# One-hots with the edges innermost, picks by one product and one sum, and three message products on ScalarE

**Trace summary.** One profiled execution on the slowest core, in us unless ns is written; L12 is line 12 of the kernel. 1 busy time (PEld: TensorE's weight loads), 2 busy tenths in 40 slices (PEclk: granted clock), 3 DMA queues, 4 the chain that ended last, 5 costly groups with the idle time before them and its releaser, 6 DMA issues. The chain is left out here.

```text
span 10686.7 us, 219506 instructions
## 1 busy us (share of the span) xinstructions
PE 7578.6 (71%) x59621; PEld 5573.7 (52%) x59621; DVE 7037.2 (66%) x17925; ACT 2352.4 (22%) x6625; POOL 7058.2 (66%) x7472
## 2 busy tenths in 40 slices
PE   1677775999899995699945554875555685555487
PEld 1677775666444443466633333773333574333377
DVE  9899996777799996777733336863333883333686
ACT  0111111001122220001112222422222342222242
POOL 0677775677566660077747775977777795777597
PEclk9755555999555557799967777987777897777798
DMA  0110111111222221011123331003333002333100
GB/s 6 10 11 10 10 10 44 29 29 29 56 73 74 72 64 52 5 29 28 27 66 89 89 87 41 27 21 92 89 89 79 20 26 55 89 87 89 44 26 21
DMA packets 892203, 506.00 MB, mean 47 GB/s; under 512 B 601959, under 2 KB 837537, under 8 KB 891136
## 3 DMA queue, kind: packets, MB, share of 16 engines
q1 hardware_dynamic: 714658, 421.91, 14.2%
q0 software_dynamic: 170336, 83.53, 5.3%
q10 hardware_dynamic: 7166, 0.08, 0.2%
HBM read 437.13 MB, written 66.85 MB: 47 GB/s over the span
## 5 line engine op out<-in xcount | busy, mean ns | idle before, releaser
L1496 POOL DMA_INDIRECT xs<-node_table,idx x2448 | 2369.1, 968 | 1072.9 <-issue 776.5
L1158 POOL DMA_INDIRECT xs<-node_table,idx x1224 | 1237.4, 1011 | 1009.5 <-ACT idx L1168 603.9
L1558 DVE SCALAR_TENSOR_TENSOR act_z<-z,act_z 128x1024 f32<-128x1024 f32 x612 | 721.0, 1220 | 1762.5 <-ACT act_z L1524 1760.1
L1789 POOL TENSOR_TENSOR peak<-alpha,xs_again 128x256 f32<-128x256 f32 x2142 | 1520.4, 745 | 222.1 <-ACT alpha L1810 216.3
L1603 PE MATMUL xt<-ident,xs 128*32 128x128 f32 x4896 | 538.8, 390 | 1529.1 <-DMA xs<-node_table,idx 1320.1
L1854 PE MATMUL acc<-peak 128*128 128x128 f32 x9792 | 1318.4, 287 | 215.4 <-DVE sums L1876 209.8
L1854 PEld LDWEIGHTS acc<-peak 128*128 128x128 f32 x9792 | 1196.8, 192 | 332.7 <-DVE sums L1876 293.0
L1603 PEld LDWEIGHTS xt<-ident,xs 128*32 128x32 f32 x4896 | 418.2, 155 | 1775.6 <-issue 1540.2
L530 POOL DMA_INDIRECT records_by_destination<-recd_in,row_in x800 | 1071.4, 1339 | 367.9 <-issue 229.4
L973 POOL DMA_INDIRECT messages_by_source<-m_msgs,m_rows x816 | 785.5, 963 | 499.9 <-issue 313.1
L1876 DVE TENSOR_TENSOR sums<-sums,acc 128x256 f32 x2448 | 889.1, 414 | 249.6 <-PE acc L1854 246.6
(11 more groups left out here) (267 smaller groups left out, 12843.1 us busy)
## 6 DMA issues: line engine op xcount, KB each, us to landing
locb<-loc_rows SPq DMA_DIRECT2D x306, 512.0 KB
xs<-node_table,idx POOLq DMA_INDIRECT x3672
m_locb<-loc_rows SPq DMA_DIRECT2D x102, 512.0 KB
xwin<-node_table SPq DMA_DIRECT2D x2448, 16.0 KB
gathered<-xs SPq DMA_DIRECT2D x306, 128.0 KB
xs_again<-gathered SPq DMA_DIRECT2D x306, 128.0 KB, 2.1
srcb<-src_rows SPq DMA_DIRECT2D x408, 64.0 KB, 2.8
c_sent_in<-messages_by_source SPq DMA_DIRECT2D x4, 3366.0 KB, 21.7
```

Source lines behind the costliest of these rows:

```text
L1158: pool.indirect_dma_start(out=xs[:, h, D * u:D * u + D], out_offset=None, in_=htab, in_offset=bass.IndirectOffsetOnAxis(ap=idx[:, h, u:u + ...
L1496: pool.indirect_dma_start(out=xs[:, h, D * u:D * u + D], out_offset=None, in_=htab, in_offset=bass.IndirectOffsetOnAxis(ap=idx[:, h, u:u + ...
L1789: pool.tensor_tensor(W[:, h, v, :].rearrange("p (k f) -> p k f", f=D), alpha[:, h, at:at + HEADS].unsqueeze(2).to_broadcast([P, HEADS, D]) ...
```

**Timings so far.**

| what | value |
|---|---|
| runs | 10685.1, 10690.22, 10693.19 us |
| profiled execution, own time / span | 10688.55 / 10686.7 us |
| busy over the span: TensorE, VectorE, ScalarE, GpSimd | 71%, 66%, 22%, 66% |
| counting, 22 to 300 us: VectorE, TensorE busy; granted clock | 274.40, 52.87 us; 1.00 |
| sort, 330 to 1778 us: VectorE, TensorE, GpSimd busy; granted clock | 1326.29, 1106.13, 1079.10 us; 0.56 |
| sort, VectorE idle before the picks (L411), on TensorE's `found` | 82.5 us |
| messages, 2760 to 3950 us: VectorE, TensorE, GpSimd, ScalarE busy; granted clock | 1099.87, 1174.94, 750.58, 296.45 us; 0.50 |

**Reference program.**

```
E = concat over 100000 edges (src, dst), dst sorted at input; N = 3125 nodes, D = 32
x = x + W0-layer:   segment_sum(h[src]*out_norm, dst) * in_norm @ W + b     # degrees: counts of src and of dst
x = x + L1-layer:   mats = (edge_attr_16 @ kernel + bias).reshape(E, 32, 32)
                    segment_sum(einsum('eij,ej->ei', mats, h[dst]), src)
x = x + plain:      segment_sum(h[src], dst)
x = x + three GATv2 layers with 8 heads, softmax over the edges of each dst
```

**Modification.** The one-hots are stored with the 16 columns innermost instead of the 128 (or 26) bins, and the comparison runs in that order; TensorE reads them with a step of 16 elements. The eight picks of a group become one product and one sum over 26. In the message loop VectorE multiplies 13 of the 17 terms; ScalarE writes the other four instead of one, from a `yb` that is four times as wide. `TERMS` is 13, `REST` is 4.

```diff
-            iota_b = sb(st, "iota_b", [P, P], BF16)
+            iota_b = sb(st, "iota_b", [P, P, SCAT], BF16)
...
-            one_lo = sb(st, "one_lo", [NP5, 2, 2, SCAT, P], BF16)
-            one_hi = sb(st, "one_hi", [NP5, 2, 2, SCAT, NHI], BF16)
+            one_lo = sb(st, "one_lo", [NP5, 2, 2, P, SCAT], BF16)
+            one_hi = sb(st, "one_hi", [NP5, 2, 2, NHI, SCAT], BF16)
...
                     dve.tensor_tensor(
-                        one_lo[:, h, k, :, :],
-                        iota_b[0:NP5, :].unsqueeze(1).to_broadcast([NP5, SCAT, P]),
-                        lo_b[:, k, bass.ds(col, SCAT)].unsqueeze(2).to_broadcast([NP5, SCAT, P]),
+                        one_lo[:, h, k, :, :], iota_b[0:NP5, :, :],
+                        lo_b[:, k, bass.ds(col, SCAT)].unsqueeze(1).to_broadcast([NP5, P, SCAT]),
                         ALU.is_equal)
...
-                                    last = pe.matmul(hist[:, k, 0:NHI], one_lo[:, h, k, u, :], one_hi[:, h, k, u, :],
+                                    last = pe.matmul(hist[:, k, 0:NHI], one_lo[:, h, k, :, u], one_hi[:, h, k, :, u],
...
-                        for w in range(GC):
-                            u = GC * v + w
-                            for k in range(2):
-                                at = NHI * (2 * w + k)
-                                last = dve.scalar_tensor_tensor(
-                                    picked[:, v % 2, k, w, :], found[:, at:at + NHI], 1.0, one_hi[:, h, k, u, :],
-                                    ALU.mult, ALU.mult, accum_out=place[:, h, k, u:u + 1])
-                        last.then_inc(col_ranked, 1)
+                        cols = slice(GC * v, GC * v + GC)
+                        dve.tensor_tensor(
+                            picked[:, v % 2, :, :, :], found[:, 0:2 * GC * NHI].rearrange("p (w k n) -> p w k n", w=GC, k=2),
+                            one_hi[:, h, :, :, cols].rearrange("p k n w -> p w k n"), ALU.mult).then_inc(col_picked, 1)
+                        dve.wait_ge(col_picked, group(i, h, v) + 1)
+                        dve.reduce_sum(place[:, h, :, cols].rearrange("p k w -> p w k"), picked[:, v % 2, :, :, :], AX_X
+                                       ).then_inc(col_ranked, 1)
...
                                 last = pe.transpose(turned[:, v % 2, k, TSTEP * w:TSTEP * w + NP5],
-                                                    one_lo[:, h, k, u, :], ident_b[0:NP5, 0:NP5])
+                                                    one_lo[:, h, k, :, u], ident_b[0:NP5, 0:NP5])
...
-                                last = pe.matmul(count[:, NHI * k:NHI * k + NHI], one_lo[:, h, k, GC * v + w, :],
-                                                 one_hi[:, h, k, GC * v + w, :], start=False,
+                                last = pe.matmul(count[:, NHI * k:NHI * k + NHI], one_lo[:, h, k, :, GC * v + w],
+                                                 one_hi[:, h, k, :, GC * v + w], start=False,
...
-                                pe.matmul(yb[:, q, 0:P], ht_sb[:, h, P * q:P * q + P],
-                                          kb[:, :, :].rearrange("p u i -> p (u i)"), start=True, stop=True)
+                                pe.matmul(yb[:, q, 0:REST * P], ht_sb[:, h, P * q:P * q + P],
+                                          kb[:, :, :, :].rearrange("p r u i -> p (r u i)"), start=True, stop=True)
                             pe.wait_ge(weighed, tile + 1)
-                            pe.matmul(y[:, u, :], ht_sb[rows_of, h, P * q:P * q + P],
+                            pe.matmul(y[:, u, 0:D * TERMS], ht_sb[rows_of, h, P * q:P * q + P],
...
-                            act.activation(prod[:, v % 2, :, EA],
-                                           yb[:, v // STRIPS, D * (v % STRIPS):D * (v % STRIPS) + D], ACT.Copy,
-                                           scale=recs[:, h, v, FREAL:FREAL + 1]).then_inc(biased, 1)
+                            for r in range(REST):
+                                at = D * (STRIPS * r + v % STRIPS)
+                                done = act.activation(prod[:, v % 2, :, TERMS + r], yb[:, v // STRIPS, at:at + D], ACT.Copy,
+                                                      scale=recs[:, h, v, FEA + TERMS + r:FEA + TERMS + r + 1])
+                            done.then_inc(biased, 1)
...
-                            prod[:, v % 2, :, 0:EA], y[:, v % STRIPS, :].rearrange("p (i k) -> p i k", k=EA),
-                            recs[:, h, v, FEA:FEA + EA].unsqueeze(1).to_broadcast([P, D, EA]),
+                            prod[:, v % 2, :, 0:TERMS], y[:, v % STRIPS, 0:D * TERMS].rearrange("p (i k) -> p i k", k=TERMS),
+                            recs[:, h, v, FEA:FEA + TERMS].unsqueeze(1).to_broadcast([P, D, TERMS]),
                             ALU.mult).then_inc(weighed, 1)
```

More of the change, by code:

```diff
@@ L47 @@
 NF = EA + 1
+TERMS = 13
+REST = NF - TERMS
 MSG = D + 1
@@ L187, in build @@
             same_key = sb(st, "same_key", [NP5, 2, 2, GC, GC * NP5], BF16)
-            picked = sb(st, "picked", [NP5, 2, 2, GC, NHI])
+            picked = sb(st, "picked", [NP5, 2, GC, 2, NHI])
             rank = sb(st, "rank", [NP5, 2, 2, SCAT])
@@ L212, in build @@
             col_ranked = sem("col_ranked")
+            col_picked = sem("col_picked")
             row_chain = sem("row_chain")
@@ L252, in one_hots @@
                     dve.tensor_tensor(
-                        one_lo[:, h, k, :, :],
-                        iota_b[0:NP5, :].unsqueeze(1).to_broadcast([NP5, SCAT, P]),
-                        lo_b[:, k, bass.ds(col, SCAT)].unsqueeze(2).to_broadcast([NP5, SCAT, P]),
+                        one_lo[:, h, k, :, :], iota_b[0:NP5, :, :],
+                        lo_b[:, k, bass.ds(col, SCAT)].unsqueeze(1).to_broadcast([NP5, P, SCAT]),
                         ALU.is_equal)
                     last = dve.tensor_tensor(
-                        one_hi[:, h, k, :, :],
-                        iota_b[0:NP5, 0:NHI].unsqueeze(1).to_broadcast([NP5, SCAT, NHI]),
-                        hi_b[:, k, bass.ds(col, SCAT)].unsqueeze(2).to_broadcast([NP5, SCAT, NHI]),
+                        one_hi[:, h, k, :, :], iota_b[0:NP5, 0:NHI, :],
+                        hi_b[:, k, bass.ds(col, SCAT)].unsqueeze(1).to_broadcast([NP5, NHI, SCAT]),
                         ALU.is_equal)
@@ L287, in _ @@
                     dve.wait_ge(loads.sem, 16 * 9)
-                    link(dve, dve.tensor_copy(iota_b[:, :], iota[:, :]))
+                    link(dve, dve.tensor_copy(iota_b[:, :, :], iota[:, :].unsqueeze(2).to_broadcast([P, P, SCAT])))
                     link(dve, dve.tensor_copy(ident_b[:, :], ident[:, :]))
@@ L668, in build @@
         k1 = sb(rec_stack, "k1", [D, NF, D])
-        kr = sb(rec_stack, "kr", [P, D, EA])
-        kb = sb(rec_stack, "kb", [P, STRIPS, D])
+        kr = sb(rec_stack, "kr", [P, D, TERMS])
+        kb = sb(rec_stack, "kb", [P, REST, STRIPS, D])
         sums = sb(rec_stack, "sums", [D, 2, WIN])
@@ L695, in _ @@
                         dve.wait_ge(turned_k, 1)
-                        link(dve, dve.tensor_copy(kr[:, :, :], kt_ps[:, 0, :].rearrange("p (k i) -> p i k", i=D)))
-                        link(dve, dve.memset(kb[:, :, :], 0.0))
+                        link(dve, dve.tensor_copy(kr[:, :, :], kt_ps[:, 0, 0:D * TERMS].rearrange("p (k i) -> p i k", i=D)))
+                        link(dve, dve.memset(kb[:, :, :, :], 0.0))
                         for u in range(STRIPS):
                             strip = slice(D * u, D * u + D)
-                            link(dve, dve.tensor_copy(kb[strip, u, :], kt_ps[strip, 1, 0:D]))
+                            for r in range(REST):
+                                bank, at = divmod(TERMS + r, EA)
+                                link(dve, dve.tensor_copy(kb[strip, r, u, :], kt_ps[strip, bank, D * at:D * at + D]))
                     else:
```

**Effect.** Faster: a run takes 2.7% less time than it did.

The changed kernel takes 10403.03 us (median of four runs, 10401.35 to 10406.13) against 10690.13 us: a ratio of 0.9732 with a 95% interval of 0.9715 to 0.9749, about 287 us faster. Its profiled execution has a span of 10401.6 us.

| stretch | before, us | after, us | difference |
|---|---|---|---|
| start to the first record row of the sort (counting is in it) | 361.8 | 230.7 | -131.1 |
| sort, first to last record row (49 halves) | 1429.2 | 1311.8 | -117.4 |
| sort to messages (no edit in the loops) | 987.8 | 991.5 | +3.7 |
| messages, first multiplication to last sum | 1220.8 | 1157.0 | -63.8 |
| summing the messages by source (no edit) | 476.4 | 486.6 | +10.2 |

What follows compares the result with a forecast made beforehand. The prediction took VectorE to bound counting, sort and messages. Savings of 130 (counting) + 150 (sort: 125 one-hots, 25 picks) + 70 (messages) = 350 us gave 10340 us, range 10240 to 10500.

Steps and rivals of the forecast that it cites:

- Counting: Counting block: contiguous comparisons cut half a pass of 16 columns from about 5.4 to 2.8 us; 50 save 130 us.
- One-hots in the sort: Sort, between two groups: faster comparisons save 2.6 us per half, nearly all counting because TensorE has slack there; 125 us.
- Picks: Sort: one product and dependent sum over 208 elements take about 0.7 instead of 0.84 us; 200 groups save 25 us.
- Messages: Message block: multiplications 0.10 us shorter give 80 us over 816 tiles; with less TensorE slack, 70 us counted.
- The term for TensorE's smaller slack: Messages: TensorE's work stays but with less slack, so 70 us were counted of the multiplications' 80 us.
- The rival of strided weight loads: Counting and sort: loads 0.3 us dearer each eat all gains, ending near 10800 us; chance of any slower result 0.04.
- the bound of 4 x 316 = 1264 ns: Messages: ScalarE's four products take at most 1264 ns and just fit the new pace of about 1.32 us.

**Why the prediction was right about the gain, and where its sum was too large.**

The main cause of the outcome is the comparison that builds the one-hots: VectorE takes about 1217 instead of 2282 ns for 2048 elements once the output and both inputs lie next to each other innermost. With the one-hots alone changed the kernel gained 235 of the 287 us; with the edges still innermost but one input read at step zero again, the comparison took 2289 ns and the kernel lost about 245 us of its gain (ratio 0.9961 to the kernel before, instead of 0.9732). The Trainium skill, "VectorE: DVE Perf Modes", section "What auto-detection actually checks", states that the engine takes its mode "2×_1P" if every tensor is 16-bit with a step of plus or minus one. The traces agree on the step, with 2282 and 2289 ns where one input has step zero and 1217 ns where none has; every operand was 16-bit in all of them.

- Counting, forecast 130 us: right. It fell by 127 us, from 271.6 to 144.5 us. TensorE's loads grew from 29 to 66 ns each, and 32 of them (2.1 us) still fit beside 2.8 us of VectorE's work.
- One-hots in the sort, forecast 125 us, nearly all on the path: right in mechanism. The stretch from the end of the picks to the next ranking, where the comparisons stand, fell from 5.50 to 2.92 us per half, and TensorE's slack took it up: its idle time behind the picks fell from 342 to 160 us. With the one-hots alone the sort was 105.5 us shorter and not 125, mainly because the old picks were slowed by the same edit, from 181 to 196 ns each (0.92 instead of 0.84 us for the eight of a group, 200 times).
- Picks, forecast 25 us ("one product and a dependent sum over 208 elements should take about 0.7"): this step failed. They took 0.83 to 0.93 us, 0.84 on average, as long as the eight picks. With the picks changed alone, reading the one-hots in runs, they took the forecast 0.70 us, the product 375 ns of it, and the sort was 20.8 us shorter; in the changed kernel the product reads the one-hots with a step of 16 elements and takes 545 ns. The estimate left out what the new order costs VectorE's other reader of the one-hots. Together the edits shortened the sort by 117 us where 150 were forecast. The Trainium skill, "Advanced Engine Details and Errata", section "Memory Cachelines", states that SBUF has lines of 16 bytes and that accesses which each go to a different line pay a penalty. A step of 16 bf16 elements is 32 bytes; the product's 545 against 375 ns and the weight loads' 66 against 29 ns agree with it.
- Messages, forecast 70 us: near, with 63.8 us, but partly by luck. The multiplications became 80.7 us shorter as forecast (80). The term for TensorE's smaller slack, 10 us, was too small: VectorE waited 30 us more, because the wide product behind ScalarE's four terms stands in one piece ahead of the next four projections. With that product narrowed to 128 columns the wait was gone, and the block 31 us shorter. The instruction of VectorE that spreads the positions of tiles in this block (`m_hot_t`, 100 times) became 12.7 us shorter, from 883 to 756 ns each; that was in no forecast and hid part of the miss; without it the block would have gained about 51 us. It was as short in all four kernels with the new message block (745 to 756 ns) and long in the three with the old one (881 to 883 ns). What in the old block lengthened it was not tested. Nor was it separated what the higher granted clock of TensorE in the changed block (0.61 instead of 0.50) gave back.
- The rival of strided weight loads, 0.3 us dearer each, that make the kernel slower: its mechanism exists (29 to 66 ns), but the price was far from the 0.3 us that it needed, and behind a slow VectorE the loads cost no time. With the comparisons slow again and the strided loads kept, counting took 272.8 us, against 271.6 us before. The forecast of 10800 us for it was too low by its own price: 32 loads of 0.33 us would fill 10.5 us per half and 526 us of counting, about 255 us more than before, and the sort would come on top.
- Not in the sum: 27 us outside the edited loops. Of these, 3.7 us lie between the sort and the messages, and 2.9 of them are the change's own: VectorE sets up the weights of the two products with 18 instructions in 4.79 us, where 6 took 1.84 us. Another 10.2 us lie in the summing of the messages by source, which has no edit. They came in all four kernels with the new picks (486.2 to 486.6 us) and in none of the three without (476.4 to 477.4 us). Why is open. The picks edit changes the number of VectorE's instructions ahead of that loop; that the place of the loop's code matters was not tested. The 13 us behind it show no such pattern: over the seven kernels that stretch took 6203 to 6224 us.

So the sum of 350 us came down to 285 us between the two traces (287 us between the medians): 33 us less in the sort, 6 us less in the messages and 27 us lost outside the edited loops, against 1 us more at the start, where the comparisons of the sort's first two halves are counted.

**What to carry to other kernels.**

Before a 16-bit elementwise operation is called bound by its element count, look at the innermost step of every operand: one that repeats an element there made the comparison here take 2282 instead of 1217 ns, and storing it expanded once (1.2 us) paid in each of 200 comparisons. Then price the new order for each other reader of the result, on the engine that sets the pace: the same step cost no time on TensorE, which had slack, and took VectorE's saving on the picks. Work moved to an idle engine may pass through one that isn't idle; the wide product on TensorE, not ScalarE's terms, cost 30 us.

**What the runs showed of the hardware that was not expected.**

Four ScalarE activations in a row over 32 columns take 0.85 us together, where one alone takes 0.32 us: the bound of 4 x 316 = 1264 ns was too high by half. A loop without any edit ran 0.2 us longer per round (8.45 against 8.25 us) in each of the four kernels in which one product and one sum replaced the eight picks, far ahead of it, with the same durations of its instructions; the cause is open.
